# One-off set-up work placed in other turns of a pipelined cross-attention kernel

## The diff under test

Work that is done once is done in other places, and nothing of it is added or dropped:

- the high and low split of the gate weights and of the bias leaves the prologue for steps of turn 0 (`gate_low`, `bias_low` on VectorE, `bias_high` on ScalarE after `exp0`)
- both qkv splits stand side by side: on ScalarE after `bias_high`, on VectorE after `copy_p0T` of turn 0
- the tables of masks and positions are made (TensorE `set_tables`) after `gate_ctx` of turn 0 and read after `gate_context`, no longer at its beginning
- VectorE's split of the dense weights goes from the end of turn 1 to turn 2, between `x1_low` and `add_cross`
- numbering of the slots goes from the end of turn 1 to the end of turn 3, and GpSimd's `slot_of` works four turns behind in place of three
- in every turn the bias product is the first of `gate_ctx` in place of the last of `gate_x`

```diff
--- before.py
+++ after.py
@@ -463,7 +463,7 @@
 
             def body(do):
                 do(expand_self, 2)
-                do(slot_of, 3)
+                do(slot_of, 4)
                 do(rstd_h1, 3)
                 do(rstd_x1, 1)
                 do(expand_cross, 2)
@@ -471,7 +471,7 @@
                 do(fuse, 0)
                 do(rstd_fused, 0)
 
-            turns(pool, body, 4)
+            turns(pool, body, 5)
 
 
             for p in range(2):
@@ -538,12 +538,15 @@
             sc.activation(wg1_hi[:, :], wg1, ACT.Copy)
             act.wait_ge(s_pe_set, 1)
             sc.activation(gw_hi[:, D:2 * D], B[2][:, 0:D], ACT.Copy).then_inc(s_hi, 1)
-            act.wait_ge(s_vec, 80)
             act.wait_ge(s_init, 28)
-            sc.activation(bias_w[:, :], hid[:, 0:D], ACT.Copy).then_inc(bias_split, 1)
-            act.wait_ge(bias_split, 1)
-            sc.activation(bias_w[0:1, :], bias_raw, ACT.Copy).then_inc(bias_split, 1)
-            sc.activation(ones_w[:, :], nhalf[:, :].to_broadcast([P, P]), ACT.Copy, scale=-2.0).then_inc(bias_split, 1)
+
+            def bias_high(j, p):
+                if once(j):
+                    sc.activation(bias_w[:, :], hid[:, 0:D], ACT.Copy).then_inc(bias_split, 1)
+                    act.wait_ge(s_vec, 80)
+                    act.wait_ge(bias_split, 1)
+                    sc.activation(bias_w[0:1, :], bias_raw, ACT.Copy).then_inc(bias_split, 1)
+                    sc.activation(ones_w[:, :], nhalf[:, :].to_broadcast([P, P]), ACT.Copy, scale=-2.0).then_inc(bias_split, 1)
 
             def split_qkv(k):
                 def step(j, p):
@@ -694,7 +697,9 @@
                 do(l_of_k, 1)
                 do(exp_self(1), 2)
                 do(exp0, 0)
+                do(bias_high, 0)
                 do(split_qkv(0), 0)
+                do(split_qkv(1), 0)
                 do(copy_pT(0), 2)
                 do(l_of_q, 1)
                 do(split_dense, 1)
@@ -705,7 +710,6 @@
                 do(copy_p2T(0), 3)
                 do(copy_p2T(1), 3)
                 do(tanh, 0)
-                do(split_qkv(1), 0)
                 do(att_high, 2)
                 do(square_fused, 0)
                 do(copy_qT, 1)
@@ -782,14 +786,20 @@
             link(ve.tensor_scalar(row_bc, row_bc, row_v[:, 0:1], None, ALU.mult))
             n_masks = step[0]
 
-            dve.wait_ge(s_hi, 1)
-            ve.tensor_tensor(wg1_lo[:, :], wg1, wg1_hi[:, :].bitcast(F32), ALU.subtract)
-            ve.scalar_tensor_tensor(gw_lo[:, 0:D], wmT, 0.5, gw_hi[:, 0:D].bitcast(F32), ALU.mult, ALU.subtract)
-            ve.tensor_tensor(gw_lo[:, D:2 * D], B[2][:, 0:D], gw_hi[:, D:2 * D].bitcast(F32), ALU.subtract).then_inc(s_read, 1)
-            dve.wait_ge(s_vec, 80)
-            dve.wait_ge(bias_split, 2)
-            ve.tensor_tensor(bias_lo, bias_raw, bias_w[0:1, :].bitcast(F32), ALU.subtract).then_inc(bias_split, 1)
             dve.wait_ge(s_init, 28)
+
+            def gate_low(j, p):
+                if once(j):
+                    dve.wait_ge(s_hi, 1)
+                    ve.tensor_tensor(wg1_lo[:, :], wg1, wg1_hi[:, :].bitcast(F32), ALU.subtract)
+                    ve.scalar_tensor_tensor(gw_lo[:, 0:D], wmT, 0.5, gw_hi[:, 0:D].bitcast(F32), ALU.mult, ALU.subtract)
+                    ve.tensor_tensor(gw_lo[:, D:2 * D], B[2][:, 0:D], gw_hi[:, D:2 * D].bitcast(F32), ALU.subtract).then_inc(s_read, 1)
+
+            def bias_low(j, p):
+                if once(j):
+                    dve.wait_ge(s_vec, 80)
+                    dve.wait_ge(bias_split, 2)
+                    ve.tensor_tensor(bias_lo, bias_raw, bias_w[0:1, :].bitcast(F32), ALU.subtract).then_inc(bias_split, 1)
 
             def split_qkv(k):
 
@@ -993,32 +1003,34 @@
                 do(norm_x1, 1)
                 do(catt_low, 4)
                 do(x1_low, 1)
+                do(split_dense, 2)
                 do(add_cross, 4)
                 do(add_vv, 2)
                 do(shift_self(0), 2)
                 do(scale_xW, 0)
                 do(shift_self(1), 2)
                 do(max0, 0)
-                do(read_tables, 0)
+                do(gate_low, 0)
                 do(x_low, 0)
                 do(add_vk, 1)
                 do(norm0, 0)
+                do(bias_low, 0)
                 do(shift_cross(0), 3)
                 do(copy_p0T, 0)
+                do(split_qkv(0), 0)
+                do(split_qkv(1), 0)
                 do(shift_cross(1), 3)
                 do(add_vq, 1)
                 do(context_low, 0)
-                do(split_qkv(0), 0)
                 do(rotate1, 1)
                 do(divide_self, 2)
                 do(rotate, 1)
                 do(gate_context, 0)
+                do(read_tables, 0)
                 do(read_counts, 0)
-                do(split_qkv(1), 0)
                 do(att_low, 2)
                 do(divide_cross, 3)
-                do(split_dense, 1)
-                do(number_slots, 1)
+                do(number_slots, 3)
 
             turns(dve, body, 5)
 
@@ -1130,10 +1142,6 @@
                 after(pe, k_evac, j)
                 split3(B[2][:, D:2 * D], xhi, xlo, wg1_hi, wg1_lo, D, KT, lambda k: slice(k * D, (k + 1) * D),
                        lambda: pe.wait_ge(xlo_done, j + 1), end=False)
-                if once(j):
-                    pe.wait_ge(s_l0, 48)
-                    pe.wait_ge(bias_split, 4)
-                te.matmul(B[2][:, D:2 * D], ones_w[:, :], bias_w[:, :], start=False, stop=False, skip_group_check=True)
 
             def scores0(j, p):
                 pe.wait_ge(xW_copied, j + 1)
@@ -1153,6 +1161,10 @@
 
             def gate_ctx(j, p):
 
+                if once(j):
+                    pe.wait_ge(s_l0, 48)
+                    pe.wait_ge(bias_split, 4)
+                te.matmul(B[2][:, D:2 * D], ones_w[:, :], bias_w[:, :], start=False, stop=False, skip_group_check=True)
                 pe.wait_ge(achi_done, j + 1)
                 for n, (part, w) in enumerate(((achi, gw_hi), (achi, gw_lo), (aclo, gw_hi))):
                     if part is aclo:
@@ -1316,7 +1328,6 @@
 
             def body(do):
                 do(project_mem, 0)
-                do(set_tables, 0)
                 do(project_cq, 3)
                 do(project_k, 1)
                 do(scores0, 0)
@@ -1332,6 +1343,7 @@
                 do(weigh_self(1), 2)
                 do(flip_probs2(0), 3)
                 do(gate_ctx, 0)
+                do(set_tables, 0)
                 do(count, 0)
                 do(flip_probs2(1), 3)
                 do(flip_att, 2)
```

## The computation

```python
# layer 0: gated attention over the context
mp = ctx @ W_mem.T
p = softmax(x @ mp.T / sqrt(256));  mc = p @ mp
gate = sigmoid(concat[x, mc] @ W_gate.T + b_gate)
x = rmsnorm(x + gate * mc) * norm_w
# layer 1: each token goes through one of two experts (vm from the integer mask)
n = rmsnorm(x) * ln_in_w
q, k, v = where(vm, n @ v_qkv, n @ l_qkv)
q, k = rotary(q, k, position_ids)          # one table of cos and sin
x = x + where(vm, ctx_ @ v_dense, ctx_ @ l_dense)   # ctx_: causal attention, 16 heads
x = x + cross_attention(rmsnorm(x), ctx) @ cdense_w
m = rmsnorm(x) * ln_post_attn_w
x = x + where(vm, mlp_v(m), mlp_l(m))      # silu(gate) * up, then down; width 688
```

## The kernel as it stood

| | us |
|---|---|
| median of three runs | 920.72 |
| the profiled execution, its own time | 920.6 |
| its span in the trace | 918.8 |
| TensorE matmul busy | 833.0 (91%) |
| VectorE busy | 652.4 (71%) |
| ScalarE busy | 499.8 (54%) |
| GpSimd busy | 504.1 (55%) |

### Profiler output for the unedited kernel

One profiled execution on the slowest core, in us unless ns is written; L12 is line 12 of the kernel. 1 busy time (PEld: TensorE's weight loads), 2 busy tenths in 40 slices (PEclk: granted clock), 3 DMA queues, 4 the chain that ended last, 5 costly groups with the idle time before them and its releaser, 6 DMA issues.

```text
span 918.8 us, 23404 instructions
## 1 busy us (share of the span) xinstructions
PE 833.0 (91%) x7263; PEld 680.8 (74%) x7264; DVE 652.4 (71%) x1427; ACT 499.8 (54%) x1429; POOL 504.1 (55%) x1040
## 2 busy tenths in 40 slices
PE   4499999999999999999999999999759999999994
PEld 3367777767777777777677777777449999999994
DVE  3678888888888888888888888887524454444541
ACT  3356666666666666666666666665423343433431
POOL 2455456555556555565555565556235666666662
PEclk9989999999999999999999999999969999999998
DMA  6001111100011100001111011000001111111110
GB/s 213 23 25 30 31 30 32 57 29 29 29 29 46 41 29 29 29 30 57 29 29 29 29 51 36 29 29 6 13 24 36 35 40 34 40 40 34 40 40 17
DMA packets 29501, 33.91 MB, mean 37 GB/s; under 512 B 5440, under 2 KB 26882, under 8 KB 29474
## 3 DMA queue, kind: packets, MB, share of 16 engines
q1 hardware_dynamic: 25250, 25.01, 9.0%
q0 software_dynamic: 4224, 8.56, 3.0%
HBM read 25.14 MB, written 8.55 MB: 37 GB/s over the span
## 4 chain that ended last, share of the span: by engine, by line
PE 41%; DVE 40%; issue 9%; ACT 5%; DMA 2%; SPq 1%; POOL 0%; ACTq 0%; POOLq 0%; DVEq 0%
PE bank L1093 28%; PE bank L1100 9%; DVE mx L857 9%; DVE bank L859 5%; DVE vbd L931 4%; DVE rot L939 4%; DVE x L908 4%; PE bank L1243 4%; DVE p0n L889 3%; ACT p L581 3%; DVE l_att L963 2%; DVE qk L919 2%; DVE att L867 1%; DVE h L983 1%; ACT x1hi L563 1%
## 5 line engine op out<-in xcount | busy, mean ns | idle before, releaser
L441 POOL TENSOR_TENSOR rot<-qk,trig 128x256 f32<-128x256 f32 x64 | 58.7, 937 | 111.9 <-DVE qk L919 111.9
L859 DVE TENSOR_TENSOR bank<-bank,mx 128x512 f32<-128x512 f32 x128 | 89.5, 700 | 4.4
L857 DVE TENSOR_REDUCE mx<-bank 128x8 f32<-128x512 f32 x128 | 87.4, 683 | 3.4 <-PE bank L1291 2.4
L387 POOL TENSOR_TENSOR tick<-nhalf 1x1 f32<-1x1 f32 x261 | 54.2, 207 | 65.0 <-DVE probs L1043 41.8
L1100 PEld LDWEIGHTS bank<-cst,probs 128*128 128x128 f32 x512 | 58.8, 141 | 40.8 <-issue 22.7
L1093 PE MATMUL bank<-mlp_hi,dense_hi 128*128 x264 | 87.8, 335 | 1.4 <-DVE dense_lo L1037 1.1
L1093 PE MATMUL bank<-qkv_hi,x1hi 128*128 128x512 f32 x192 | 85.0, 443 | 0.0
L459 POOL TENSOR_TENSOR kexp<-ckT,cst 128x1024 f32<-128x1024 f32 x32 | 61.5, 1922 | 42.9 <-PE bank L1291 42.9
L1100 PE MATMUL bank<-cst,probs 128*128 128x128 f32 x512 | 80.9, 281 | 3.9 <-ACT probs L670 3.0
L1093 PE MATMUL bank<-mlp_lo,dense_hi 128*128 x264 | 84.4, 322 | 0.0
L395 POOL TENSOR_TENSOR rstd<-v,nhalf 128x1 f32<-128x1 f32 x129 | 72.9, 565 | 10.1
(11 more groups left out here) (220 smaller groups left out, 2497.8 us busy)
## 6 DMA issues: line engine op xcount, KB each, us to landing
xcT<-in_xcT SPq DMA_DIRECT2D x32, 192.0 KB, 2.4
mlp_raw<-in_mlp_w SPq DMA_DIRECT2D x32, 134.0 KB, 2.4
xin<-in_x SPq DMA_DIRECT2D x32, 128.0 KB
h_rows<-h SPq DMA_DIRECT2D x32, 128.0 KB, 1.7
cin<-in_ctx SPq DMA_DIRECT2D x32, 64.0 KB
mlp_lo<-in_qkv_w SPq DMA_DIRECT2D x2, 768.0 KB, 7.5
mlp_lo<-in_l_w SPq DMA_DIRECT2D x1, 640.0 KB, 4.5
kself<-h_rows,gi POOLq DMA_INDIRECT x33, 2.9
```

What stands on the lines that cost most here:

```text
L387: gp.tensor_tensor(tick[:, n:n + 1], nhalf[0:1, :], nhalf[0:1, :], ALU.add)
L441: gp.tensor_tensor(dst[:, :, lo:lo + HD // 2], src[:, :, hi:hi + HD // 2], trig[:, HD + lo:HD + lo + HD // 2].unsqueeze(1).to_broadcast([P ...
L857: ve.tensor_reduce(ms, s3, AX.X, ALU.max).then_inc(m_done[h], 1)
L859: ve.tensor_tensor(s3, s3, ms.unsqueeze(2).to_broadcast([P, HH, SEQ]), ALU.subtract).then_inc(done[h], 1)
```

## Timing with the edit

The edit hardly moved the run time (+0.15%).

The changed kernel takes 922.16 us, the median of 22 executions (919.88 to 923.34), beside 920.78 us for the kernel before (22 executions). The ratio is 1.0015, with a 95% interval of 1.0009 to 1.0021: slower by 0.8 to 1.9 us. Its profiled execution took 921.05 us with a span of 919.2 us, so it is about 1 us faster than the usual one, and the profiles alone show less than the whole loss.

The account below looks back on a forecast made before the run. Only the first four turns could gain; after them each turn takes 19.4 us with TensorE nearly full. The terms -1.0 - 4.3 + 1.2 + 2.8 gave -1.3 us, so 919.4 us, range 916.8 to 921.8.

Parts of the forecast that it names:

- Turns 0 and 1 gain 1.0 + 4.3 us: First two turns: context product no longer behind the bias product, 1.0 us; x1 freed of dense split and numbering, 4.3 us.
- The dense split in turn 2 costs 1.2 us: Turn 2: the 2.4 us split stands ahead of the score shifts; VectorE's waits for TensorE leave 1.2 us of cost.
- The numbering in turn 3 costs 2.8 us: Turn 3: the 4.8 us numbering stands ahead of the dense addition, where VectorE had 1.05 us to spare; 2.8 us counted.
- Nothing is lost after turn 3: Later turns: each takes 19.4 us with TensorE nearly full, the second phase is untouched; only the bias product's 0 to 0.5 us.
- The bias product behind the wait is hidden: 0 to 0.5 us: Steady turns: context product some 0.1 us later behind TensorE's wait for transposed probabilities, hidden by VectorE; 0 to 0.5 us in all.
- The strongest way to the other side: Slower outcome: bias product unhidden in 32 turns, 3.2 us, and numbering's whole 3.8 us in turn 3, ending at 924.8 us.

## Afterwards

### Why the prediction missed

The forecast was 919.4 us (916.8 to 921.8), a gain of 1.3 us; measured were 922.16 us and a loss of 0.15%. **The main cause of the loss is the slot numbering in turn 3.** It holds back x1 of pair 3 by 2.8 us, and the idle time that it brings TensorE is followed by half clock, which takes 1.6 us more. With it alone put back to turn 1 the changed kernel takes 916.74 us, 0.9961 of the kernel before. The second cause is the bias product: with it alone put back to the gate's first half from pair 1 on, the kernel takes 919.11 us, 0.9985 of before. Either one undone turns the loss to a gain. The loss itself is small and less certain than its parts: a second series of the changed kernel gave 0.07%, with an interval (0.9998 to 1.0016) that includes none.

- *Turns 0 and 1 gain 1.0 + 4.3 us.* The sum came near, but by two errors that cancel: x1 of pair 1 ends 4.9 us earlier. Turn 0 gave 2.4 us, not 1.0: the bias product alone gave 1.2, and the rest goes with VectorE's qkv split, beside which a GpSimd addition of 0.19 us had taken 1.42 (and still did with the bias product moved alone). Turn 1 added 2.5 us, not 4.3: x1 began 6.5 us earlier, but straight into GpSimd's expansion, where it took 2.10 us in place of 0.48. The forecast had left that stall out; it had hit a cast of the numbering before.
- *The dense split in turn 2 costs 1.2 us.* The lead at the ends of x1 went from 4.9 to 4.3 us, so the whole turn lost 0.6. How much of that is the split stays open: no run took it back alone, and the kernel before ran more of this turn at half clock.
- *The numbering in turn 3 costs 2.8 us.* That is what it cost by x1 of pair 3, whose lead fell from 4.33 to 1.53 us, and with the numbering back in turn 1 that turn is 2.8 us shorter. Its reason holds too: the lead at the starts of x1 fell by 3.4 us, and 0.6 of that comes back, as x1 itself takes 0.48 us and not 1.11. The price was right, and the step behind it was missing.
- *Nothing is lost after turn 3.* Here the sum failed first. The numbering leaves TensorE idle for 2.99 us, and its granted clock is 0.57 between 82 and 86 us, where it was 1.00 before. That took 1.6 us, the whole lead that was left. With 16 transposes put in the gap the clock stayed at 1.00, x1 of pair 4 came 1.27 us earlier, the turn took 18.68 us in place of 20.23, and the kernel took 919.89 us. The forecast treated the idle of TensorE as time only, though in the profile before the same engine had run at half clock after 5.64 us of idle in turn 1 (14 score products in 1.93 us, beside 1.06 in turn 3). The Trainium skill, "TensorE: Matmul & The Clock Gate", section "What's actually happening", says that the gate passes half or all of the clock by how busy the engine has lately been; the filled gap agrees.
- *The bias product behind the wait is hidden: 0 to 0.5 us.* This step failed too, and it is worth more than the whole loss. With the product put back the time is 0.30% under the changed kernel, 2.8 us, or 2.0 by the second series. The traces show two parts: between pairs 4 and 31 the changed kernel takes 1.3 us more (524.87 against 523.56), and the end of the first phase another 0.9 us (45.19 against 44.25), where the last cross scores ran at half clock; that this comes from the pipeline being late is read from the profiles, not tested. The prediction saw the 0.1 us on TensorE and took it as hidden by VectorE; the way it seems to have taken was ScalarE's copy of the flipped probabilities, tanh, GpSimd's chain and an x1 of 1251 ns in place of 1197. That chain is read from the groups, not tested link by link. Leaving the product out gives 920.05 us, no better than putting it back: at its old place it was as good as free.
- *The strongest way to the other side*, 924.8 us, had the bias product not hidden (0.1 us in each of 32 turns, 3.2 us) and the numbering at its whole 3.8 us. It named both causes, but not the clock. In the steady turns the bias product cost half of that, 0.05 us a turn. So the mechanism of the bias product was seen, and weighed too lightly.

The measured ledger, by the profiled executions: 0.1 us behind at pair 4, 0.7 at pair 31, 1.6 at the last store of the first phase, 0.4 at the end. The 1.2 us between the last two come from the second phase, whose first tile's 24 products took 5.60 us in this execution and 6.53 in the profiled one of before, again by when the full clock returned. The medians are 1.4 us apart, so about 1 us of the loss isn't in the profiled executions, and its place stays open. So does why 27 turns of the kernel before took 0.7 us more than with the product put back in the changed kernel. The dense split, the tables and the later slot stores were not taken back one by one.

### What to carry to other kernels

Price one-off work by two places, not one: what it frees where it leaves, and what waits for it where it goes. In turn 1 the numbering sat in a wait that a stalled x1 would have filled anyway (0.95 us dearer), and in turn 3 it stood in front of a full TensorE (2.8 us, and 1.6 more by the clock). An instruction that fills a wait of its engine is free only there; moved behind the wait, a product that held TensorE for 0.12 us cost 2.0 to 2.8 us over the kernel. Where a change opens an idle gap on TensorE, add what the products behind the gap cost at half clock.

### What the runs showed of the hardware

- A gap of 2.99 to 3.15 us on TensorE was followed by half clock in all four profiles with the numbering in turn 3 and nothing in the gap (granted clock of 0.57 to 0.64 between 82 and 86 us, 20.21 to 20.23 us from x1 of pair 3 to that of pair 4); with 1.91 us of transposes in it and 1.39 us of gap left, that turn took 18.68 us and the clock was 1.00. Transposes of the identity were activity enough here. Shorter gaps were no guarantee: in turn 1 of the same five profiles, ahead of x1 of pair 1, gaps of 2.46 to 2.48 us were followed by half clock too (0.57 to 0.65 between 41 and 45 us).
- A gain on the other engines in the cold part of the program can be gone one turn later: with the bias product moved alone, x1 of pair 0 came 1.24 us earlier and x1 of pair 1 only 0.30. Between 26 and 34 us 8 of the 12 products with the qkv weights ran at their half-clock length, against 4 of 12 before, which fits; it was not tested alone.
- The stall of VectorE beside GpSimd's expansion (1.89 us) moves with the order: 1.89 us on a cast of the numbering before, 2.10 on x1 after, 1.79 on a 128x32 multiplication of the numbering in turn 3, and 1.86 on another cast with the numbering put back. It goes the other way too: a GpSimd addition of 0.19 us took 1.42 while VectorE ran a weight split of 1.82 us.
